# Second attention of a two-layer transformer kernel: from four computed blocks of scores to three, with a mean of values for the fourth

## The chip, the cores and the metric

The kernel runs on one core of one Trainium2 chip. The metric is the device time of the whole program in microseconds (us): one launch that computes both layers for 1024 tokens (4 batches of 256). Three runs of the kernel before gave 768.05, 763.34 and 770.48 us.

## The reference, cut to what matters

The program is two layers, each an attention and a feed-forward layer that both read the same normalized input and are added to the residual. The change touches the attention of the second layer:

```
xn = _layernorm(x, axis=-1)
x = x + _L1_attn_ref(xn, Wq, Wk, Wv, Wo) + _L1_ffn_ref(xn, w_gate_up, w_proj)

# _L1_attn_ref, 16 heads of 16 columns, T = 256
q = (x @ Wq).reshape(B, T, H, Dh)
k = (x @ Wk).reshape(B, T, H, Dh)
v = (x @ Wv).reshape(B, T, H, Dh)
scores = jnp.einsum('bthd,bshd->bhts', q, k)
mask = jnp.tril(jnp.ones((T, T), dtype=scores.dtype))
scores = scores * mask
attn = jax.nn.softmax(scores / T ** 0.5, axis=-1)
out = jnp.einsum('bhts,bshd->bthd', attn, v).reshape(B, T, H * Dh)
return out @ Wo
```

The mask multiplies. A masked score is 0, not minus infinity, so a masked key still has the weight exp(0 - m) / sum in the softmax, and its value still counts. The `_L1_ffn_ref` is a gated layer with ternary weights (64 values to a scale) and an RMS norm on the hidden values.

## The kernel before, in words

All matmuls that must be near fp32 exact are done in a rounded type (F32R) as sums of products of high and low parts: `three` (L181) issues high times high, high times low and low times high. The high part is a cast, usually on ScalarE, and the low part is a subtraction, usually on VectorE. `L.XTh` and `L.XTl` are the transposed, normalized input in this form, `[128, 2, 1024]`.

Stages in order: `first_projection`, `latent_attention` (the first attention, which already works on 384 of 512 columns; its cast is L767, its low half L690, its context L625), `routed_experts`, `shared_expert`, and then for the second layer `second_norm` (L1889), `second_projection` (L1444), `ternary_ffn` (L1747) and `second_attention` (L1495). Each stage is one block: all engines meet at its end. Within a block every engine has its own program, in order, and the engines meet only at semaphores. Nothing is planned at run time; the order on each engine is the loop as written.

`second_norm`: VectorE computes mean and variance and scales (L150), PE transposes, ScalarE and VectorE split into high and low. GpSimd meanwhile makes the low halves of the query, key and value weights (L1919).

`ternary_ffn`: 16 pieces of hidden values. PE makes gate and up (L1782, L1783), ScalarE the silu, VectorE the product, ScalarE its cast and its square, VectorE the low half, GpSimd the sum of squares. Then PE does eight down projections (L1815, L1817), with 16 small matmuls against ones behind the second (L1824) for the norms; VectorE scales each result into the residual (L1872). SP's transfers of queries and keys run under it.

`second_attention`: a unit is one head of one batch, u = 16 b + h, 64 units. For each unit:
- PE `scores(u)` (L1577): two matmuls, 128 queries each against 256 keys, into `s_ps`.
- VectorE `mask(u)` (L1681): two operations that multiply by the mask and by 1/16 and give the row's maximum; `negate(u)` (L1689) makes the exponential's bias, two numbers a row.
- ScalarE `exp(u)` (L1648): two exponentials with their sums, in place in `sm` (four buffers).
- VectorE `invert(u)` (L1693), GpSimd `tensor_mul` (L1743): the normalized weights `pn` (three buffers).
- PE `turn(u)` (L1587): four transposes of 128x128 into `t_ps`.
- ScalarE `probs_hi(u)` (L1655) and VectorE `probs_lo(u)` (L1698): high and low parts of 512 columns.
- PE `context(u)` (L1601): four matmuls, two blocks of keys times two parts, which add to `c_ps`. Four heads share a `c_ps`: `vz` holds the values in zero-padded windows, so that each head writes its own 32 rows (16 for the high, 16 for the low part).

Every fourth unit the context is split (`context_hi` L1660, `context_lo` L1702). Once a batch PE does `output(b)` (24 matmuls), VectorE `add_out(b)`, SP the store, and `values(b + 1)` (12 matmuls) makes the next batch's values, which `values_hi` (L1639) and `values_lo` (L1712) put into `vz`.

The loops run over steps. In step s PE does scores s, turn s-5, context s-7; ScalarE probs_hi s-6, exp s-2; VectorE mask s-1, invert s-3, negate s-1, probs_lo s-6. `output` of a batch follows context at step 25, 41, 57 and so on, `values(b + 1)` comes at step 10, 26, 42. `values(0)` comes ahead of the loop on PE, and its splits ahead of the loops on ScalarE and VectorE. GpSimd first sets both `vz` to zero (L1739) and then normalizes unit after unit. The mask table `tril` and the output weights are fetched by SP at the start of the stage (L1550, L1551), and VectorE waits for both before its first operation.

## Time and profile before

| what | us |
|---|---|
| three runs | 768.05, 763.34, 770.48 (median 768.05) |
| span of the profiled execution, first to last instruction | 764.0 |
| PE busy | 644.1 (84%) |
| VectorE (DVE) busy | 558.6 (73%) |
| ScalarE (ACT) busy | 491.3 (64%) |
| GpSimd (POOL) busy | 351.9 (46%) |
| second_norm, from the last down projection before it | from 545 |
| ternary_ffn | from 574 |
| second_attention | from 628.3 to the end |

The profile gives no time of its own for the profiled execution beside its span. The busy shares are means over seven stages with different limits; in the second attention the shares are far higher than these. PE's busy time takes in overlapping, pipelined matmuls.

### The profile page before, as it was taken

Reading aid. Unit: us, or ns where it says so; the run is one execution under the profiler, and the core shown is the slowest. Engines: PE = TensorE matmul, PEld = TensorE weight load, DVE = VectorE, ACT = ScalarE, POOL = GpSimd, SP = SyncE. Lnnn points to the kernel's source line nnn. Section 1 sums busy time; section 2 is a strip of 40 time slices with the busy share of each in tenths; the row PEclk is TensorE's granted clock in tenths of the full one; section 3 lists DMA queues with packets and bytes.
Section 4 is the critical chain, followed back from the end, with each engine's and each line's share of the span. In section 5 each row is a group of like instructions: output and inputs, shape, how many; then the busy total and the mean of one; then the engine's idle time right before and its main releaser. Section 6 shows DMA issues by size and latency. Waiting matters only on the chain. (4 is left out here: it accounts for less than half of the span.)

```text
span 764.0 us, 13196 instructions
## 1 busy us (share of the span) xinstructions
PE 644.1 (84%) x3894; PEld 561.7 (74%) x3894; DVE 558.6 (73%) x1495; ACT 491.3 (64%) x1277; POOL 351.9 (46%) x269
## 2 busy tenths in 40 slices
PE   3679999998999967878978769698689887999997
PEld 3658888988988855767866656586657685887876
DVE  5767876766767756899898939858535627889885
ACT  3637777976977858756866636233237706889885
POOL 0333544544544601457665664515106617456553
PEclk9669999999999997989999989799779996899999
DMA  9042033032010124534444372101049980000000
GB/s 310 28 161 107 2 122 120 9 115 73 2 66 16 35 98 121 170 106 126 140 132 131 103 252 80 28 15 35 1 181 150 122 106 35 1 15 1 15 15 15
DMA packets 39494, 64.21 MB, mean 84 GB/s; under 512 B 2944, under 2 KB 30336, under 8 KB 39424
## 3 DMA queue, kind: packets, MB, share of 16 engines
q1 hardware_dynamic: 37888, 59.18, 27.5%
q0 software_dynamic: 1536, 4.20, 1.7%
q8 instruction: 32, 0.52, 0.3%
q14 instruction: 38, 0.31, 0.1%
HBM read 50.00 MB, written 13.37 MB: 83 GB/s over the span
## 5 line engine op out<-in xcount | busy, mean ns | idle before, releaser
L1242 POOL TENSOR_TENSOR rw2l<-raw,rw2h 128x1024 fp32r<-128x1024 f32 x23 | 62.3, 2709 | 87.1 <-ACT rw2h L1158 86.4
L1743 POOL TENSOR_TENSOR pn<-sm,rs 128x512 f32<-128x512 f32 x64 | 66.5, 1042 | 49.6 <-DVE rs L1693 36.2
L842 POOL TENSOR_TENSOR qt<-qt,bt 64x512 f32<-64x512 f32 x32 | 41.2, 1287 | 75.8 <-DVE qt L708 74.6
L1199 DVE TENSOR_TENSOR rw1l<-raw,rw1h 128x1024 fp32r<-128x1024 f32 x46 | 69.5, 1514 | 4.8 <-ACT rw1h L1153 4.0
L1648 ACT ACTIVATE sm<-sm,nm 128x256 f32<-128x256 f32 x128 | 64.4, 509 | 2.3 <-DVE nm L1689 2.3
L845 POOL TENSOR_TENSOR ql<-qt,qh 128x512 fp32r<-128x512 f32 x32 | 41.2, 1289 | 34.6 <-ACT qh L804 34.6
L183 PE MATMUL rd_ps<-rw2h,ath 128*128 128x256 f32 x92 | 29.8, 324 | 25.3 <-DVE y L1213 25.1
L690 DVE TENSOR_TENSOR ptl<-t_ps,pth 128x384 fp32r<-128x384 f32 x64 | 35.7, 558 | 20.9 <-ACT pth L767 18.1
L1681 DVE CUSTOM_DVE_ANT_0 sm<-s_ps,tril 128x256 f32<-128x256 f32 x128 | 49.8, 438 | 0.4 <-PE s_ps L1577 0.3
L1153 ACT CAST rw1h<-raw 128x1024 fp32r x46 | 47.3, 1065 | 4.2 <-PEq L115 4.2
L767 ACT CAST pth<-t_ps 128x384 fp32r<-128x384 f32 x64 | 30.4, 475 | 27.8 <-PE t_ps L614 27.2
L1158 ACT CAST rw2h<-raw 128x1024 fp32r<-128x1024 f32 x23 | 24.2, 1054 | 36.7 <-PE rd_ps L185 36.3
L1698 DVE TENSOR_TENSOR ptl<-t_ps,pth 128x512 fp32r<-128x512 f32 x64 | 44.2, 690 | 3.7 <-ACT pth L1655 3.2
L1587 PE MATMUL t_ps<-consts,pn 128*128 128x128 f32 x256 | 43.8, 296 | 3.6 <-DVE ptl L1698 2.8
L1655 ACT CAST pth<-t_ps 128x512 fp32r<-128x512 f32 x64 | 37.5, 586 | 13.6 <-PE t_ps L1587 13.5
L183 PE MATMUL o_ps<-wvh,cxh 128*128 128x256 f32 x128 | 38.0, 297 | 8.3 <-DVE cxl L685 8.3
L183 PEld LDWEIGHTS rd_ps<-rw2h,ath 128*128 128x128 f32 x92 | 19.9, 216 | 30.7 <-issue 30.0
L1601 PE MATMUL c_ps<-pth,vz 128*128 128x256 f32 x128 | 40.0, 333 | 0.2 <-DVE ptl L1698 0.2
L1577 PE MATMUL s_ps<-ks,qs 48*128 48x256 f32 x128 | 34.3, 352 | 5.1 <-DVE mx L1681 5.0
L1587 PEld LDWEIGHTS t_ps<-consts,pn 128*128 128x128 f32 x256 | 28.6, 147 | 13.1 <-issue 6.7
L751 ACT ACTIVATE sm<-sm,least 128x128 f32<-128x128 f32 x64 | 25.8, 403 | 17.0 <-DVE least L666 16.9
L185 PE MATMUL o_ps<-wvh,cxl 128*128 128x256 f32 x128 | 36.7, 287 | 0.0
(299 smaller groups left out, 2518.9 us busy)
## 6 DMA issues: line engine op xcount, KB each, us to landing
raw<-in_w SPq DMA_DIRECT2D x23, 512.0 KB, 3.9
raw<-in_w SPq DMA_DIRECT2D x8, 1024.0 KB, 7.0
pk<-in_pairs SPq DMA_DIRECT2D x8, 960.0 KB, 4.8
qs<-heads SPq DMA_DIRECT2D x6, 512.0 KB, 17.0
ks<-heads SPq DMA_DIRECT2D x6, 512.0 KB, 39.8
expert_rows<-zero SPq DMA_DIRECT2D x1, 2944.0 KB, 16.3
xg<-expert_rows SPq DMA_DIRECT2D x23, 128.0 KB, 2.3
expert_results<-y SPq DMA_DIRECT2D x23, 128.0 KB, 1.7
```

The costliest lines, as they stand in the source:

```text
L183: nc.tensor.matmul(out, wh, xh, start=start, stop=False, skip_group_check=True)
L842: nc.gpsimd.tensor_add(qt[a % 2][rows, :], qt[a % 2][rows, :], bt[b % 2][rows, :]).then_inc(q_added, 1)
L845: nc.gpsimd.tensor_sub(ql[p % 2][:, j, c * CH:(c + 1) * CH], qt[a % 2][:], qh[p % 2][:, j, c * CH:(c + 1) * CH]).then_inc(q_lo, 1)
L1153: nc.scalar.copy(w1h[i % 2][:, :, m].unsqueeze(1), L.raw1[:, bass.ds(e, 1), :, m]).then_inc(w1_hi, 1)
L1199: nc.vector.tensor_sub(w1l[i % 2][:, :, m].unsqueeze(1), L.raw1[:, bass.ds(e, 1), :, m], w1h[i % 2][:, :, m].unsqueeze(1)).then_inc(w1_lo, 1)
L1242: nc.gpsimd.tensor_sub(w2l[i % 2][:], raw2[i % 2][:], w2h[i % 2][:]).then_inc(w2_lo, 1)
L1587: mm = nc.tensor.transpose(t_ps[u % 2][:, k, r * P:(r + 1) * P], pn[u % 3][:, r, k * P:(k + 1) * P], CN[:, C_ID:C_ID + P])
L1601: mm = nc.tensor.matmul(c_ps[g % 2][:], v, part[u % 3][:, k, :], start=(h % 4 == 0 and k == 0 and i == 0), stop=(h % 4 == 3 and k == 1 and ...
L1648: ins = nc.scalar.activation(ex[u % 4][:, r, :], sm[u % 4][:, r, :], ACT.Exp, bias=nm[i][:, r:r + 1], accum_out=sums[i][:, r:r + 1])
L1681: ins = nc.vector.tensor_tensor_reduce(out=sm[u % 4][:, r, :], in0=s_ps[u % 2][:, r, :], in1=tril[:, r * S:(r + 1) * S], scale=S ** -0.5, ...
L1698: nc.vector.tensor_sub(ptl[u % 3][:], t_ps[u % 2][:], pth[u % 3][:]).then_inc(pt_lo, 1)
L1743: nc.gpsimd.tensor_mul(pn[u % 3][:], ex[u % 4][:], rs[u % 4][:].unsqueeze(2).broadcast_to([P, 2, S])).then_inc(normed, 1)
```

## The change

The 256 x 256 scores of a unit are four blocks of 128 x 128. The block of queries 0 to 127 against keys 128 to 255 is masked entirely, so its scores are 0 whatever the keys are. All 128 keys then have the same weight, and their part of the output is that weight times the sum of their values. The change subtracts from every token of a batch the mean `xbar` of the normalized input over the batch's late half (tokens 128 to 255), before the value projection. The values are then relative to the mean value of the late keys, `vbar`, and the late block adds nothing for the early queries but to the softmax's sum. As weights sum to 1, `vbar` is added back once to the context. So three blocks remain: 384 columns instead of 512 in the masks, exponentials, normalization, transposes, splits and context matmuls.

The masked keys' part of the sum, 128 exp(-m), is made by one more column, which holds log 128: the exponential runs over 129 columns. `mask` of the early block now has a maximum that starts from 0.

Unit order and step distances are the same. `sm` is two buffers instead of four and the exponential writes to `ex`, four buffers of its own, so `mask(u)` waits for the exponential of unit u-2 (before: for the normalization of u-4), and `exp(u)` for the normalization of u-4. There are two reciprocals instead of one. `values(0)` moves from ahead of the loop to step 5 on PE, and its splits to step 6. GpSimd centres the input: four operations of 512 columns for batch 0 ahead of the memsets, and for batch b + 1 one after each of the normalizations of units 16b + 2 to 16b + 5. `values(b)` waits for it.

The diff, cut to its core:

```diff
@@ second_attention
+        LIVE = 3 * P
+        sm = [L.sb(f"sm1_{i}", [P, LIVE + 2], ctx=ctx) for i in range(2)]
+        ex = [L.sb(f"ex1_{i}", [P, LIVE + 2], ctx=ctx) for i in range(4)]
+        pn = [L.sb(f"pn1_{i}", [P, LIVE], ctx=ctx) for i in range(3)]
+        xcf = L.sb("xcf", [P, KD, S], ctx=ctx)
+        xch, xcl = ([L.sb(f"{name}{i}", [P, KD, S], F32R, ctx=ctx) for i in range(2)] for name in ("xch", "xcl"))
...
                 def values(b):
                     wait(pe, added, b - 1)
+                    pe.wait_ge(centred, b + 1)
...
-                            mm = three(nc, x_ps[b % 2][:, r * D:(r + 1) * D], L.XTh[:, k, x], L.XTl[:, k, x],
+                            mm = three(nc, x_ps[b % 2][:, r * D:(r + 1) * D], xch[b % 2][:, k, x], xcl[b % 2][:, k, x],
...
-                        mm = nc.tensor.matmul(s_ps[u % 2][:, r, :], qs[r0:r0 + 48, g, q],
-                                              ks[r0:r0 + 48, g, b * S:(b + 1) * S], start=True, stop=True,
+                        mm = nc.tensor.matmul(s_ps[u % 2][:, r, 0:(r + 1) * P], qs[r0:r0 + 48, g, q],
+                                              ks[r0:r0 + 48, g, b * S:b * S + (r + 1) * P], start=True, stop=True,
...
-                    for k in range(2):
-                        for r in range(2):
-                            mm = nc.tensor.transpose(t_ps[u % 2][:, k, r * P:(r + 1) * P],
-                                                     pn[u % 3][:, r, k * P:(k + 1) * P], CN[:, C_ID:C_ID + P])
+                    for i, part in enumerate((2, 0, 1)):
+                        mm = nc.tensor.transpose(t_ps[u % 2][:, i * P:(i + 1) * P],
+                                                 pn[u % 3][:, part * P:(part + 1) * P], CN[:, C_ID:C_ID + P])
...
-                            mm = nc.tensor.matmul(c_ps[g % 2][:], v, part[u % 3][:, k, :],
+                            mm = nc.tensor.matmul(c_ps[g % 2][:, k * P:S], v,
+                                                  part[u % 3][:, k * S:S + k * P],
...
-                values(0)
                 for step in range(U + 12):
                     if 0 <= step < U:
                         scores(step)
+                    if step == 5:
+                        values(0)
...
@@ ScalarE
-                values_hi(0)
                 def exp(u):
                     act.wait_ge(negated, u + 1)
+                    wait(act, normed, u - 3)
                     i = u % 4
-                    for r in range(2):
-                        ins = nc.scalar.activation(ex[u % 4][:, r, :], sm[u % 4][:, r, :], ACT.Exp, bias=nm[i][:, r:r + 1],
-                                                   accum_out=sums[i][:, r:r + 1])
-                    ins.then_inc(exped, 1)
+                    nc.scalar.activation(ex[i][:, 0:S], sm[u % 2][:, 0:S], ACT.Exp, bias=nm[i][:, 0:1],
+                                         accum_out=sums[i][:, 0:1])
+                    nc.scalar.activation(ex[i][:, S:LIVE + 1], sm[u % 2][:, S:LIVE + 1], ACT.Exp, bias=nm[i][:, 1:2],
+                                         accum_out=sums[i][:, 1:2]).then_inc(exped, 1)
...
-                    nc.scalar.copy(pth[u % 3][:], t_ps[u % 2][:]).then_inc(pt_hi, 1)
+                    nc.scalar.copy(pth[u % 3][:], t_ps[u % 2][:, 0:LIVE]).then_inc(pt_hi, 1)
...
-                    nc.scalar.copy(cxh[g % 4][:], c_ps[g % 2][:]).then_inc(cx_hi, 1)
+                    nc.scalar.activation(cxh[g % 4][:], c_ps[g % 2][:], ACT.Identity,
+                                         bias=L.vbar[:, g % 4, g // 4:g // 4 + 1]).then_inc(cx_hi, 1)
...
                 for step in range(U + 12):
+                    if step == 6:
+                        values_hi(0)
...
@@ VectorE
                 def mask(u):
                     dve.wait_ge(scored, u + 1)
-                    wait(dve, normed, u - 3)
-                    for r in range(2):
-                        ins = nc.vector.tensor_tensor_reduce(
-                            out=sm[u % 4][:, r, :], in0=s_ps[u % 2][:, r, :],
-                            in1=tril[:, r * S:(r + 1) * S], scale=S ** -0.5, scalar=-3.0e38,
-                            op0=ALU.mult, op1=ALU.max, accum_out=mx[u % 4][:, r:r + 1])
-                    ins.then_inc(masked, 1)
+                    wait(dve, exped, u - 1)
+                    nc.vector.tensor_tensor_reduce(
+                        out=sm[u % 2][:, 0:S], in0=s_ps[u % 2][:, 1, :], in1=tril[:, S:2 * S], scale=S ** -0.5,
+                        scalar=-3.0e38, op0=ALU.mult, op1=ALU.max, accum_out=mx[u % 4][:, 0:1])
+                    nc.vector.tensor_tensor_reduce(
+                        out=sm[u % 2][:, S:LIVE], in0=s_ps[u % 2][:, 0, 0:P], in1=tril[:, 0:P], scale=S ** -0.5,
+                        scalar=0.0, op0=ALU.mult, op1=ALU.max, accum_out=mx[u % 4][:, 1:2]).then_inc(masked, 1)
...
-                    nc.vector.reciprocal(rs[u % 4][:], sums[u % 4][:]).then_inc(inverted, 1)
+                    nc.vector.reciprocal(rs[u % 4][:, 0:2], sums[u % 4][:, 0:1].broadcast_to([P, 2]))
+                    nc.vector.reciprocal(rs[u % 4][:, 2:3], sums[u % 4][:, 1:2]).then_inc(inverted, 1)
...
-                    nc.vector.tensor_sub(cxl[g % 4][:], c_ps[g % 2][:], cxh[g % 4][:]).then_inc(cx_lo, 1)
+                    nc.vector.scalar_tensor_tensor(out=cxl[g % 4][:], in0=c_ps[g % 2][:],
+                                                   scalar=L.vbar[:, g % 4, g // 4:g // 4 + 1], in1=cxh[g % 4][:],
+                                                   op0=ALU.add, op1=ALU.subtract).then_inc(cx_lo, 1)
...
+                for i in range(2):
+                    nc.vector.memset(sm[i][:, LIVE:LIVE + 2], float(np.log(P))).then_inc(filled, 1)
                 dve.wait_ge(w_landed, 32)
-                values_lo(0)
                 for step in range(U + 12):
+                    if step == 6:
+                        values_lo(0)
...
@@ GpSimd
+                def centre(b, i):
+                    x = slice(b * S, (b + 1) * S)
+                    wait(pool, centring, 3 * b + i)
+                    if i == 0:
+                        wait(pool, centred, b)
+                        nc.gpsimd.tensor_sub(xcf[:], L.XTh[:, :, x],
+                                             L.xbar[:, :, b:b + 1].broadcast_to([P, KD, S])).then_inc(centring, 1)
+                    elif i == 1:
+                        nc.gpsimd.tensor_add(xcf[:], xcf[:], L.XTl[:, :, x]).then_inc(centring, 1)
+                    elif i == 2:
+                        wait(pool, v_done, b - 1)
+                        nc.gpsimd.tensor_copy(xch[b % 2][:], xcf[:]).then_inc(centring, 1)
+                    else:
+                        nc.gpsimd.tensor_sub(xcl[b % 2][:], xcf[:], xch[b % 2][:]).then_inc(centred, 1)
+
+                for i in range(4):
+                    centre(0, i)
                 for i in range(2):
                     nc.gpsimd.memset(vz[i][:].bitcast(F32), 0.0).then_inc(vz_zero, 1)
...
-                    nc.gpsimd.tensor_mul(pn[u % 3][:], ex[u % 4][:],
-                                         rs[u % 4][:].unsqueeze(2).broadcast_to([P, 2, S])).then_inc(normed, 1)
+                    nc.gpsimd.tensor_mul(pn[u % 3][:].rearrange("p (i c) -> p i c", c=P),
+                                         ex[u % 4][:, 0:LIVE].rearrange("p (i c) -> p i c", c=P),
+                                         rs[u % 4][:].unsqueeze(2).broadcast_to([P, 3, P])).then_inc(normed, 1)
+                    if u % H1 in (2, 3, 4, 5) and u // H1 + 1 < B:
+                        centre(u // H1 + 1, u % H1 - 2)
@@ ternary_ffn, PE, among the down projections
+                    if t == 2:
+                        pe.wait_ge(xbar_ready, 1)
+                        for g in range(H1 // 4):
+                            for k in range(KD):
+                                mm = nc.tensor.matmul(vb_ps[:, g, :], L.wvz[:, k, g, :], L.xbar[:, k, :],
+                                                      start=(k == 0), stop=(k == KD - 1), skip_group_check=True)
+                        mm.then_inc(vbar_done, 1)
@@ ternary_ffn, VectorE, at its start
+                for part, x in zip(tail, (L.XTh, L.XTl)):
+                    late = x[:].rearrange("p k (b s) -> p k b s", b=B)[:, :, :, P:S]
+                    nc.vector.tensor_reduce(part[:], late, AX.X, ALU.add).then_inc(part_sum, 1)
+                dve.wait_ge(part_sum, 2)
+                nc.vector.tensor_add(tail[0][:], tail[0][:], tail[1][:]).then_inc(part_sum, 1)
+                dve.wait_ge(part_sum, 3)
+                nc.vector.tensor_scalar(L.xbar[:], tail[0][:], 1.0 / P, None, ALU.mult).then_inc(xbar_ready, 1)
@@ ternary_ffn, VectorE, at its end
+                dve.wait_ge(vbar_done, 1)
+                nc.vector.tensor_copy(L.vbar[:], vb_ps[:])
@@ second_norm, GpSimd
+                nc.gpsimd.memset(L.wvz[:], 0.0).then_inc(cleared, 1)
                 for i, (hi, lo, j) in enumerate(parts):
                     pool.wait_ge(w_hi, i + 1)
                     nc.gpsimd.tensor_sub(lo[:], L.w_qkv[:, j], hi[:])
+                pool.wait_ge(cleared, 1)
+                for k in range(KD):
+                    nc.gpsimd.tensor_copy(
+                        L.wvz[:, k].rearrange("p g (j c) -> p (g j) c", c=2 * DH1)[:, :, 0:DH1],
+                        L.w_qkv[:, 2, k, :].rearrange("p (h c) -> p h c", c=DH1))
```

## Rows read from the trace of the kernel before

**Rows 1.** Busy time by stretch: start:end length, each engine, PEclk, DMA share, GB/s.

```profile
630.00:635.00 5.00, 1.61 (x13) 1.27 (x12) 1.47 (x7) 1.93 (x3) 5.00 (x2) 0.95 0.40 143
...
650.00:655.00 5.00, 5.00 (x23) 4.55 (x23) 2.79 (x9) 3.16 (x11) 1.95 (x2) 0.50 0.00 0
655.00:660.00 5.00, 5.00 (x35) 4.06 (x35) 3.82 (x17) 4.13 (x14) 1.78 (x2) 1.00 0.00 0
660.00:670.00 10.00, 9.91 (x68) 8.12 (x69) 10.00 (x47) 10.00 (x36) 6.55 (x7) 1.00 0.01 3
```

**Rows 2.** Order of time, VectorE, one unit: start, duration, operation, count, idle before.

```profile
701.33 0.41 DVE L1681 CUSTOM_DVE_ANT_0 sm<-s_ps,tril 128x256 f32<-128x256 f32 x1
...
702.02 0.16 DVE L1693 RECIPROCAL rs<-sums 128x2 f32<-128x2 f32 x1
...
702.13 0.17 DVE L1689 TENSOR_SCALAR nm<-mx 128x2 f32<-128x2 f32 x1
...
702.21 0.69 DVE L1698 TENSOR_TENSOR ptl<-t_ps,pth 128x512 fp32r<-128x512 f32 x1
...
702.82 0.41 DVE L1681 CUSTOM_DVE_ANT_0 sm<-s_ps,tril 128x256 f32<-128x256 f32 x1
...
704.64 0.41 DVE L1681 CUSTOM_DVE_ANT_0 sm<-s_ps,tril 128x256 f32<-128x256 f32 x1
```

**Rows 3.** Order of time, ScalarE: the casts of two neighbouring units.

```profile
700.74 0.59 ACT L1655 CAST pth<-t_ps 128x512 fp32r<-128x512 f32 x1
...
702.23 0.59 ACT L1655 CAST pth<-t_ps 128x512 fp32r<-128x512 f32 x1
```

**Rows 4.** Order of time, PE: the transposes of a unit and its first context matmul.

```profile
703.05 0.63 PE L1587 MATMUL t_ps<-consts,pn 128*128 128x128 f32 x4
...
703.43 0.36 PE L1601 MATMUL c_ps<-pth,vz 128*128 128x256 f32 x1
```

**Rows 5.** The chain of waits: first scores after the batch seams (start, duration).

```profile
681.45 0.43 PE s_ps L1577 x2
...
710.34 0.43 PE s_ps L1577 x2
```

**Rows 6.** Order of time at the stage's start, by engine; first, a row of the transfers.

```profile
tril<-in_tril SPq DMA_DIRECT2D x1, 256.0 KB, 4.1
...
628.29 8.67 POOL L1739 MEMSET vz<- 128x5120 f32 x2 [19.78 <-POOLq L1785]
638.39 4.16 POOL L1743 TENSOR_TENSOR pn<-sm,rs 128x512 f32<-128x512 f32 x4 [1.43 <-DVE rs L1693]
...
634.97 2.01 DVE L1689 TENSOR_SCALAR nm<-mx 128x2 f32<-128x2 f32 x1
...
639.21 0.24 DVE L1689 TENSOR_SCALAR nm<-mx 128x2 f32<-128x2 f32 x1
...
633.41 1.28 ACT L1648 ACT_TABLE_LOAD   x1
...
643.37 1.11 PE L1587 MATMUL t_ps<-consts,pn 128*128 128x128 f32 x4
...
645.99 1.11 PE L1587 MATMUL t_ps<-consts,pn 128*128 128x128 f32 x4
```

**Rows 7.** Groups of instructions, first attention, 384 and 128 columns: busy, mean ns | idle.

```profile
L690 DVE TENSOR_TENSOR ptl<-t_ps,pth 128x384 fp32r<-128x384 f32 x64 | 35.7, 558 | 20.9 <-ACT pth L767 18.1
...
L767 ACT CAST pth<-t_ps 128x384 fp32r<-128x384 f32 x64 | 30.4, 475 | 27.8 <-PE t_ps L614 27.2
...
L625 PE MATMUL c_ps<-ptl,c 128*128 128x128 f32 x64 | 17.7, 277 | 0.0
```

**Rows 8.** Order of time in the second norm, VectorE and GpSimd.

```profile
548.87 2.39 DVE L150 TENSOR_SCALAR xn<-XR,mv,rstd 128x256 f32<-128x256 f32 x4
...
548.88 1.26 POOL L1919 TENSOR_TENSOR wv_l<-w_qkv,wv_h 128x512 fp32r<-128x512 f32 x1
```

**Rows 9.** Order of time in the ternary layer, PE.

```profile
612.75 1.84 PE L1824 MATMUL n_ps<-ones,acc_sq 128*128 128x2 f32 x16
```

22 lines of the change are left out of this document (13 added, 9 removed).

## The prediction

> **What bounds the kernel now.** The change lives in the second attention, the last 136 us of a 764.0 us span, so I read that stage: first the busy time of the engines by stretch, then the order of time of one unit (one head of one batch; 64 in all) on each engine, then the chain of waits for the batches, then the start of the stage.
>
> From 660 on, VectorE and ScalarE are busy 10.00 of 10.00 us and PE 9.91 [rows 1]. One unit takes 1.49 us on VectorE: two masks 0.69, reciprocal 0.11, negation 0.08, low half 0.61, then the next mask, with nothing between. Every fourth unit the low half of the context makes it 1.82 [rows 2], so a group of four is 3 x 1.49 + 1.82 = 6.29. ScalarE has the same period, from one cast to the next, and is full too [rows 3]. PE starts four transposes at 703.05, four context matmuls at 703.43, and its two score matmuls stand ahead [rows 4]; its wait inside a unit is small. So three engines are nearly level, and VectorE leads. One batch is 710.34 - 681.45 = 28.89 [rows 5], of which 4 x 6.29 = 25.2 is groups and 3.7 the output and value projections between batches.
>
> The start of the stage is slow for other reasons. GpSimd zeroes the two value buffers until 636.96; the first negation on VectorE, two numbers wide, lasts 2.01 us and ends with that memset; the first normalization starts at 638.39, and a unit then takes 2.62 us on PE (643.37 to 645.99) [rows 6], since the granted clock is 0.50 until 655 (the 1.2 GHz level; 2.4 after), after a stretch from 630 to 635 in which PE was busy 1.61 of 5.00 us [rows 1].
>
> **Part by part.**
>
> *A unit in the steady stretch.* The same two operations of the first attention at 384 columns measure 475 and 558 ns [rows 7] against 0.59 and 0.69 at 512 [rows 3, 2]: 128 columns are worth 0.11 on ScalarE and 0.13 on VectorE. VectorE: 1.49 - 0.13 (mask) - 0.13 (low half) + 0.04 (a second reciprocal; a small operation here takes 0.08 to 0.11, and part of it hides in the 0.11 that the negation already waits) = 1.27. ScalarE: 1.49 - 0.11 (cast) - 0.11 (exponential; the one extra column is nothing) = 1.27. PE: one transpose less, 0.38 / 4 = 0.10, and two context matmuls at 128 columns. A narrow matmul of this type takes 277 ns in the first attention, less than the 0.36 of the wide one here [rows 7, 4], but the weight load in front stays, so I take 0.06 for both; the score matmul I cost at nothing, its load too stays. PE: at most 1.32. The context's low half becomes a three-operand form, 0.40 in place of 0.33. Group: 4 x 1.27 + 0.40 = 5.48 on VectorE, 5.3 on PE and on ScalarE; taken 5.5. The batch becomes 28.89 - 4 x 0.79 = 25.7, or 0.20 less a unit. The 57 units that run at full clock save **11.3** (8 to 12.5: the upper end has PE's slack intact, the lower one loses 0.06 a unit to three engines within 4% of each other).
>
> *Two score buffers for four, and a mask that waits for the exponential two units back.* Loop: masks 0.55, reciprocals and negation 0.33, perhaps a cast in front on ScalarE 0.37, exponentials 1.0: 2.3 of two periods, 2.7. It fits, so nothing; see the rivals.
>
> *Centring on GpSimd*, four operations of 128x512 a batch. A normalization of that size is 1.04 [rows 6], a subtraction into the rounded type 1.26 [rows 8]; I take 1.15 each. Batch 1's lie in the slow start and are hidden by PE's low clock. Those of batches 2 and 3 follow four normalizations of 0.8 each, so GpSimd needs 1.95 for a unit that otherwise takes 1.37. That alone would be taken up by buffers. But a negation issued while GpSimd is in an operation ends with that operation: 2.01 us behind the memset, 0.24 instead of 0.17 behind a normalization (639.21, normalization ending 639.43) [rows 6]. Today it falls in the gap before the normalization; with GpSimd filled it falls inside a centring operation, and VectorE, the bounding engine, stands for some 0.7 us. Four a batch, 2.8, less what the wait for the output swallows, two batches: **+4.5** (0 to 5.6: at zero the lag is all absorbed). The Trainium skill ("SBUF — State Buffer", SBUF: two separate sides) says that VectorE and GpSimd share one port pair as an exclusive lock, held for a whole instruction; it would make the stand certain, and the rows agree, 2.01 us being the rest of the memset.
>
> *The start of the stage.* Until now GpSimd began with the memsets; now the centring of batch 0, 4 x 1.15 = 4.6, comes ahead of them. Say the stage begins at 630.3 (below; before 628.29). Memsets run from 634.9 to 643.7. The mask table lands 4.1 us after its issue [rows 6], so mask 0 is at about 634.9, its negation is held to the end of the first memset, the next one to the end of the second, 643.7. Mask 3 must wait for exponential 1: 645.3. Then scores 5, and behind them on PE, in order, the value projection that used to run while everything waited anyway: 12 matmuls, at the low clock 0.21 each (0.12 at full), 2.6 us. First transposes about 649, and queued behind the projection are also ScalarE's next cast and exponential. Two short steps and a full one at about 2.3 (2.62 less 0.21 for a transpose and 0.1) follow: transposes of unit 3 at 654.5, before 645.99. That is +8.5, 2.0 of it from before the stage. PE's steady load starts some 8 us later, so I let the clock return near 662 instead of 655; more work is done per low-clock microsecond, and at equal unit the lag is **+7.2** (4.9 if the clock returned at 655 in any case; 9.5 if at 665).
>
> *Before the stage* (in those 7.2). The end of the ternary layer: eight small matmuls between the down projections, on a PE that VectorE waits for. Sixteen such take 1.84 [rows 9], so 0.9, plus 0.1 for the refill and 0.1 for the copy after the last sum: 1.1 (0.9 to 1.3). The sums over late tokens on VectorE (2 x 1024 columns at 0.13 for 128, and two small steps: 2.5) lie under ScalarE's table load and PE's first hidden matmuls, for which VectorE waits, and what is late is caught up in the rounds behind, which PE sets; were that cover gone, it would be 2.5. In the norm: two copies on GpSimd behind the low halves. Four scale operations on VectorE take 2.39 us there, begun just ahead of a GpSimd subtraction of 1.26 [rows 8]; the copies, 256 columns each and so half of 1.04 to 1.26, would hold the ones behind it: +0.9 (0 to 1.2). The memset of the padded weights, 1/10 of the 8.67, lies in GpSimd's wait for ScalarE: nothing.
>
> *The tail.* The last unit's transpose, casts and contexts are shorter: **-0.4**.
>
> Sum: 7.2 - 11.3 + 4.5 - 0.4 = 0.0. On the profiled span of 764.0 that is 764.0; the median of three runs is 768.05, 4 above it, and the prediction is made on the median: **768**.
>
> **Rivals.**
> 1. *The start and the centring cost less* (0.23). The clock returns with little delay (+4.9) and the centring is swallowed by buffers and by the output's wait (+0.5): 4.9 - 11.3 + 0.5 - 0.4 = -6.3, and with the upper saving -7.5 to -9: 760. For it: VectorE is idle some microseconds at each batch's seam, which is where the centring falls; before, the clock returned in the middle of an even load. Against: the first rows of negation.
> 2. *The mask-exponential loop closes* (0.19). Place: the wait of the mask on the exponential two units back. It decides once mask, negation, wait for the cast and exponentials exceed two periods of 1.37; my estimate is 2.3 and lacks the hand-overs and ScalarE's order, where a cast may itself wait for PE. At 3.0 the period is 1.5 and the 11.3 are gone, but not the other terms: 768 + 10 = 778. For it: ScalarE is full, so no delay there is caught up. Against: 0.4 us of room.
> 3. *Table reloads* (0.03). The cast of the context becomes an activation with a bias. If its table were another than the exponential's, 16 pairs of loads would come, at 1.28 each [rows 6]: +41, 809. The Trainium skill ("ScalarE: Activation LUTs", Table sets: the hidden batching unit) has identity in every set, by which this costs nothing.
> 4. Narrow matmuls running slower per column than wide ones would cost PE 0.3 a unit; the row of the first attention excludes it. That blocks aren't saved at all is excluded by the code.
>
> **How the numbers follow.** Forecast (no change that can be told): 0.52, its own range 762 to 774. One per cent, 7.7 us, is about what these runs tell from nothing (they spread over 7). Rival 1 puts half of its chance beyond 1% faster; a forecast with low terms adds some: faster 0.22. Rivals 2 and 3, and 4.5 with 9.5 and only 8 saved (+5 or more), give slower 0.19. Same 0.59. The range runs from rival 1 to rival 2: 758 to 778.
>
> **What would show it.** Masks of neighbouring units 1.27 to 1.4 apart in the steady stretch (rival 2: 1.5, with VectorE idle before the mask, released by the exponential). Transposes of unit 3 near 654, the first of all near 649, and a granted clock of 0.50 until about 662. Negations of 0.5 us and more behind centring operations in batches 1 and 2 (GpSimd's pass over units 2 to 5); if they are short, that term was wrong. The stage beginning 2 us later. The prediction fails low if PE comes back to full clock at 655 and negations stay at 0.17; it fails high if the period stays above 1.45.

## The result and the profile after

The kernel after takes **769.0 us** (median of 20 runs, 763.9 to 775.2) against 767.2 for the kernel before (20 runs, 763.1 to 770.5). The ratio is 1.004, 95% interval 1.0023 to 1.0058: about 3 us, 0.4%, slower (the medians are 1.8 apart, the means 2.6). The forecast was no change, 768. The time lies in the range, but the difference is clear of noise, and it has to be explained why 128 fewer columns in so many operations give nothing.

The profiled execution took 771.4 us, 2.3 above its median; its span is 769.2 (before 764.0). So the two profiles are some 5 apart, 2 to 3 us more than the kernels are: what follows from single rows of about that size has to be held against the other runs. The busy time by stretch, second attention (columns as in [rows 1]):

```profile
640.00:650.00 10.00, 4.54 (x16) 3.73 (x17) 7.02 (x27) 3.73 (x16) 7.60 (x5) 0.50 0.00 0
650.00:660.00 10.00, 8.36 (x40) 6.59 (x39) 8.60 (x35) 7.64 (x25) 6.93 (x8) 0.67 0.00 0
660.00:670.00 10.00, 10.00 (x52) 8.73 (x53) 7.15 (x43) 6.72 (x26) 3.79 (x5) 0.69 0.01 2
670.00:680.00 10.00, 9.62 (x68) 8.15 (x67) 9.65 (x61) 10.00 (x40) 5.80 (x7) 1.00 0.00 1
680.00:690.00 10.00, 8.66 (x54) 7.74 (x54) 9.34 (x43) 7.44 (x27) 8.87 (x10) 0.84 0.01 2
...
700.00:710.00 10.00, 9.63 (x67) 8.16 (x68) 9.65 (x63) 10.00 (x41) 6.08 (x8) 1.00 0.02 4
710.00:720.00 10.00, 8.66 (x66) 7.68 (x65) 9.28 (x40) 6.48 (x24) 7.77 (x9) 1.00 0.00 0
```

Read the PE column and PEclk. Before, full clock came at 655 and PE was busy 9.91 by 660 [rows 1]. Now PE has 4.54 of 10 from 640 on, the clock is mixed until 670, and in each stretch with centring (680, 710) PE falls to 8.66 while GpSimd is at 8.87 and 7.77. In the first the clock falls as well, to 0.84.

The start of the stage, in order of time (several engines):

```profile
631.27 1.04 POOL L1763 TENSOR_TENSOR xcf<-XTh,xbar 128x512 f32<-128x512 f32 x1 [21.37 <-POOLq L1828]
...
635.61 8.67 POOL L1776 MEMSET vz<- 128x5120 f32 x2
...
635.90 0.42 DVE L1691 CUSTOM_DVE_ANT_0 sm<-s_ps,tril 128x256 f32<-128x256 f32 x1 [4.48 <-DMA tril<-in_tril]
...
636.57 7.73 DVE L1701 TENSOR_SCALAR nm<-mx 128x2 f32<-128x2 f32 x1
...
644.34 0.51 ACT L1654 ACTIVATE ex<-sm,nm 128x256 f32<-128x256 f32 x1 [11.80 <-DVE nm L1701]
...
650.49 0.84 PE L1593 MATMUL t_ps<-consts,pn 128*128 128x128 f32 x3
...
655.62 0.52 PE L1593 MATMUL t_ps<-consts,pn 128*128 128x128 f32 x3 [0.75 <-DVE ptl L1711]
```

The negation of two numbers lasts 7.73 us, from 636.57 to the end of both memsets (before 2.01 [rows 6]); the first exponential waits for it. From 631.2 to 646 little else happens.

The steady stretch, VectorE and the ScalarE activation of a context:

```profile
704.53 0.56 DVE L1711 TENSOR_TENSOR ptl<-t_ps,pth 128x384 fp32r<-128x384 f32 x1
705.00 0.41 DVE L1691 CUSTOM_DVE_ANT_0 sm<-s_ps,tril 128x256 f32<-128x256 f32 x1
...
705.75 0.56 DVE L1711 TENSOR_TENSOR ptl<-t_ps,pth 128x384 fp32r<-128x384 f32 x1
...
705.92 0.46 ACT L1668 ACTIVATE cxh<-c_ps,vbar 128x256 fp32r<-128x256 f32 x1
...
706.41 0.48 DVE L1715 SCALAR_TENSOR_TENSOR cxl<-c_ps,vbar,cxh 128x256 fp32r<-128x256 f32 x1
...
706.81 0.41 DVE L1691 CUSTOM_DVE_ANT_0 sm<-s_ps,tril 128x256 f32<-128x256 f32 x1
```

A unit is 1.22 us (one low half `ptl` to the next), down from 1.49 [rows 2]. Masks at 705.00 and 706.81 are 1.81 apart where a context comes, so a group is 3 x 1.22 + 1.81 = 5.47, down from 6.29. In the steady stretch the group is as short as forecast. The centring in the loop:

```profile
680.86 1.05 POOL L1763 TENSOR_TENSOR xcf<-XTh,xbar 128x512 f32<-128x512 f32 x1
...
682.65 1.28 POOL L1766 TENSOR_TENSOR xcf<-xcf,XTl 128x512 f32<-128x512 f32 x1
...
681.13 0.79 DVE L1701 TENSOR_SCALAR nm<-mx 128x2 f32<-128x2 f32 x1
...
682.99 0.96 DVE L1701 TENSOR_SCALAR nm<-mx 128x2 f32<-128x2 f32 x1
...
686.63 1.02 DVE L1701 TENSOR_SCALAR nm<-mx 128x2 f32<-128x2 f32 x1
```

Three negations a batch end with a centring operation and take 0.79, 0.96 and 1.02 instead of 0.15. The first attention, untouched, has the same rows as before (558 and 475 ns).

### The profile page after: what moved, and what is told of

The parts are those of the page before. It is cut to its first block and busy times, and to the rows that moved or that the text cites. A ratio compares the mean times of both kernels' runs of the same rounds, so it can differ in the third digit from the quotient of the medians.

```text
span 769.2 us, 13259 instructions
## 1 busy us (share of the span) xinstructions
PE 637.9 (83%) x3846; PEld 558.5 (73%) x3846; DVE 559.5 (73%) x1566; ACT 481.1 (63%) x1277; POOL 357.9 (47%) x288
## 5 line engine op out<-in xcount | busy, mean ns | idle before, releaser
L1199 DVE TENSOR_TENSOR rw1l<-raw,rw1h 128x1024 fp32r<-128x1024 f32 x46 | 71.4, 1555 | 4.8 <-ACT rw1h L1153 3.9
L1780 POOL TENSOR_TENSOR pn<-ex,rs 128x384 f32<-128x384 f32 x64 | 52.9, 828 | 47.1 <-DVE rs L1706 41.7
L690 DVE TENSOR_TENSOR ptl<-t_ps,pth 128x384 fp32r<-128x384 f32 x64 | 35.7, 558 | 21.5 <-ACT pth L767 18.6
L767 ACT CAST pth<-t_ps 128x384 fp32r<-128x384 f32 x64 | 30.4, 475 | 27.7 <-PE t_ps L614 27.1
L1584 PE MATMUL s_ps<-ks,qs 48*128 48x128 f32 (+1 forms) x128 | 33.6, 346 | 14.2 <-DVE mx L1695 13.2
L1654 ACT ACTIVATE ex<-sm,nm 128x256 f32<-128x256 f32 x64 | 32.8, 512 | 15.0 <-DVE nm L1701 14.7
L1593 PE MATMUL t_ps<-consts,pn 128*128 128x128 f32 x192 | 36.0, 299 | 6.6 <-DVE ptl L1711 5.9
L1663 ACT CAST pth<-t_ps 128x384 fp32r<-128x384 f32 x64 | 30.5, 476 | 13.1 <-PE t_ps L1593 12.4
L1691 DVE CUSTOM_DVE_ANT_0 sm<-s_ps,tril 128x256 f32<-128x256 f32 x64 | 33.8, 528 | 6.1 <-DMA tril<-in_tril 4.5
L751 ACT ACTIVATE sm<-sm,least 128x128 f32<-128x128 f32 x64 | 25.8, 403 | 17.3 <-DVE least L666 17.3
L1711 DVE TENSOR_TENSOR ptl<-t_ps,pth 128x384 fp32r<-128x384 f32 x64 | 35.5, 555 | 0.9 <-ACT pth L1663 0.6
L184 PE MATMUL o_ps<-wvl,cxh 128*128 128x256 f32 x128 | 36.1, 282 | 0.0
L1607 PE MATMUL c_ps<-pth,vz 128*128 128x256 f32 (+1 forms) x128 | 36.0, 302 | 0.1
```

Of the source, the lines that this page charges most:

```text
L184: nc.tensor.matmul(out, wh, xl, start=False, stop=False, skip_group_check=True)
L1199: nc.vector.tensor_sub(w1l[i % 2][:, :, m].unsqueeze(1), L.raw1[:, bass.ds(e, 1), :, m], w1h[i % 2][:, :, m].unsqueeze(1)).then_inc(w1_lo, 1)
L1593: mm = nc.tensor.transpose(t_ps[u % 2][:, i * P:(i + 1) * P], pn[u % 3][:, part * P:(part + 1) * P], CN[:, C_ID:C_ID + P])
L1607: mm = nc.tensor.matmul(c_ps[g % 2][:, k * P:S], v, part[u % 3][:, k * S:S + k * P], start=(h % 4 == 0 and k == 0 and i == 0), stop=(h % 4 ...
L1691: nc.vector.tensor_tensor_reduce(out=sm[u % 2][:, 0:S], in0=s_ps[u % 2][:, 1, :], in1=tril[:, S:2 * S], scale=S ** -0.5, scalar=-3.0e38, o ...
L1711: nc.vector.tensor_sub(ptl[u % 3][:], t_ps[u % 2][:, 0:LIVE], pth[u % 3][:]).then_inc(pt_lo, 1)
```

## The experiments

The table has all runs that the text speaks of. Time is the ratio to the kernel before, with its 95% interval. The other columns, in us, are read from each trace as starts of instructions: `pn` is the first normalization and "unit 10" is the low half `ptl` of unit 10, both counted from the issue of `tril`; then the stretches between low halves of units 10, 22, 38, 54 and 63, and from there to the end; "clock" is when the granted clock is back at 1.00 for good (but for a short later fall in some), counted like the first two. A range behind a ratio is its interval.

| run | ratio | pn | unit 10 | 10-22 | 22-38 | 38-54 | 54-63 | end | clock |
|---|---|---|---|---|---|---|---|---|---|
| before | 1 | 9.7 | 35.4 | 22.6 | 28.9 | 28.2 | 11.4 | 8.8 | 26 |
| after | 1.0040 | 14.6 | 41.6 | 23.2 | 27.3 | 25.3 | 9.8 | 10.2 | 35 |
| e1 no loop centring | 0.9995 (0.997-1.002) | 14.6 | 41.6 | 20.4 | 26.1 | 25.3 | 9.8 | 8.8 | 35 |
| e2 blocks alone | 0.9827 (0.979-0.986) | 10.3 | 33.9 | 20.1 | 25.6 | 24.3 | 9.6 | 8.6 | 26 |
| e4 values first | 1.0037 (1.001-1.006) | 14.6 | 38.6 | 23.2 | 30.0 | 25.3 | 9.8 | 8.8 | 32 |
| e9 additions alone | 1.0015 (0.999-1.004) | 9.7 | 33.3 | 22.6 | 28.9 | 27.9 | 11.5 | 8.8 | 21 |
| e3 no negation | 0.9897 (0.986-0.993) | 12.6 | 35.4 | 20.2 | 25.8 | 24.7 | 9.7 | 8.7 | 28 |
| e10 centring early | 0.9944 (0.992-0.997) | 10.3 | 36.3 | 20.4 | 26.1 | 25.3 | 9.8 | 8.8 | 28 |
| e12 plain context | 0.9995 (0.997-1.002) | 14.6 | 41.5 | 21.4 | 26.9 | 24.7 | 9.6 | 8.6 | 35 |
| e6 zeroing elsewhere | 0.9941 (0.992-0.996) | 7.9 | 34.9 | 21.7 | 27.3 | 25.0 | 9.8 | 8.8 | 28 |
| e7 both | 0.9923 (0.989-0.995) | 7.7 | 34.7 | 20.2 | 25.8 | 24.8 | 9.7 | 8.8 | 28 |
| e11 all three | 0.9906 (0.988-0.993) | 7.7 | 34.7 | 20.2 | 25.8 | 24.8 | 9.7 | 8.8 | 28 |
| e5 before, no negation | 0.9936 (0.991-0.996) | 8.2 | 33.6 | 22.1 | 28.4 | 27.4 | 11.5 | 8.8 | 25 |
| e8 before, both | 0.9948 (0.992-0.998) | 8.3 | 30.6 | 22.1 | 28.4 | 27.4 | 11.5 | 8.8 | 18 |
| e13 centre(0) early | 0.9970 (0.995-0.999) | 10.3 | 36.2 | 21.6 | 27.3 | 25.3 | 9.8 | 10.2 | 28 |
| e14 all, values first | 0.9865 (0.983-0.990) | 8.4 | 32.2 | 20.2 | 25.8 | 24.8 | 9.7 | 8.7 | 25 |

The stage of before and of e9 is the same code, yet unit 10 comes at 35.4 and 33.3, by the clock alone. A difference of about 2 us in that column says nothing by itself.

**What the blocks are worth, and what stands outside the stage.** e2 keeps the three blocks and drops centring, mean and additions, with `values(0)` ahead of the loop, so it leaves the late keys' part of the early queries' context out; e9 is the kernel before with only the additions in the norm and the ternary layer. The core of e2, against after:

```diff
-                    pe.wait_ge(centred, b + 1)
...
-                            mm = three(..., xch[b % 2][:, k, x], xcl[b % 2][:, k, x],
+                            mm = three(..., L.XTh[:, k, x], L.XTl[:, k, x],
...
-                for i in range(4):
-                    centre(0, i)
```

> The changed kernel's 384-column loop alone: no centring, no mean of values, values from the uncentred input with the first projection ahead of the loop as before, nothing added in the norm and the ternary layer. The late keys' part of the early queries' context is left out. Theory A (the narrower loop saves what was forecast, and the costs are in what surrounds it): batch to batch 25.3 us for 28.9, 10 to 12 us below the kernel before, about 756, ratio 0.985. Rival B (the tighter wait of mask on exponential, or the seams, eat the saving): at most 6 us, 761 or more, ratio 0.992 or more. Rival C (PE stays at the low clock longer at the start, whatever is added): turn of unit 3 as early as before but the clock back only near 666.

> The kernel before with only what the change adds ahead of the stage: the memset and the two copies on GpSimd in the norm, the sums over late tokens, the eight mean matmuls and the copy of the result in the ternary layer; its output is that of the kernel before. By the prediction +2.0 us. Theory A (a row that counts 16 for eight matmuls written was read as 16 matmuls, so the eight new ones cost 1.85 and not 0.9): +2.5 to 3, 770, ratio 1.0035. Rival B (PE's additions are hidden behind VectorE's, or the copies in the norm delay nothing): at most +1, 768, ratio 1.001.

e2 gave 753.1, 13 us less than before; e9 767.2 against 766.2, about 1 us, not told from nothing. So the cost is the centring and what goes with it: 16 us between e2 and after. The parts measured below (7 for the centring, 3.5 for the context's form, 1 ahead of the stage, nothing for the order alone) give some 12; each is uncertain by about 2, and where the other 4 lie is not shown.

**The centring in the loop.** In e1 batches 1 to 3 read the centred input of batch 0:

```diff
-                    if u % H1 in (2, 3, 4, 5) and u // H1 + 1 < B:
-                        centre(u // H1 + 1, u % H1 - 2)
```

> The changed kernel without the centring of batches 1 to 3 (the twelve GpSimd operations between the normalizations); their values are made from batch 0's centred input, so this part of the computation is left out. Theory A (the centring costs by negations that VectorE cannot finish while GpSimd is in an operation): batches 1 and 2 each lose 2 to 2.5 us less, and the start of the stage a little less too, so 4 to 5 us below the changed kernel, about 765, ratio to the kernel before 0.997; all negations of the steady stretch at 0.15 us. Rival B (the lag is taken up by the buffers and by the wait for the output at the seam): less than 1 us below the changed kernel, 769, ratio 1.003.

766.9, 0.45% below after, some 3.5 us, between the two theories. The batch 22-38 goes from 27.3 to 26.1, so the centring costs 1.2 a batch; 10-22 goes from 23.2 to 20.4, which holds a fall of the clock too (in e13, which centres in the loop but has no such fall, it is 21.6: again 1.2 above e1). The stretch 38-54 is shorter than 22-38 also without centring, 25.3 in e1, as it has no value projection in it; it is no measure of what the centring costs.

The centring of batch 1 falls into the slow start. e12 (below) has it, e1 has not, and in both the clock stays at 0.50 until 35 us into the stage. e12 first, then e1:

```profile
655.73 1.04 DVE L1700 TENSOR_SCALAR nm<-mx 128x2 f32<-128x2 f32 x1
...
657.60 0.90 PE L1593 MATMUL t_ps<-consts,pn 128*128 128x128 f32 x3
...
655.00:668.00 13.00, 13.00 (x54) 11.27 (x54) 10.51 (x46) 8.14 (x29) 8.58 (x9) 0.50 0.01 2
```

```profile
657.71 0.90 PE L1593 MATMUL t_ps<-consts,pn 128*128 128x128 f32 x3
...
655.00:668.00 13.00, 13.00 (x54) 11.30 (x54) 9.22 (x45) 8.15 (x29) 4.76 (x6) 0.50 0.00 1
```

The negation is held in e12, 1.04, but PE is full in both, the transposes of unit 3 start 24.1 us into the stage in both, and unit 10 comes at 41.5 and 41.6. Batch 1's centring costs nothing there.

**Order at the start.** e4 puts `values(0)` and its splits back ahead of the loops:

```diff
+                values(0)
                 for step in range(U + 12):
...
-                    if step == 5:
-                        values(0)
```

> The changed kernel with the first value projection and its two splits ahead of the loops again. Theory A (of the start's 6 us, the projection at the low clock in front of the first transposes costs 2.6, and the held negations the rest): the first transposes come near 16 us after the start of the stage for 19.2, unit 6 about 2 us earlier than in the changed kernel, 767.5, ratio 1.000. Rival B (everything at the start waits for GpSimd's memsets anyway, and the projection fills idle time): no gain, 769 to 770; and by a third reading the exponentials queued behind the split, which waits for the first memset, make it slower by 1 to 2 us.

770.1: nothing gained, as its rival had it. Unit 10 comes 3.0 sooner, and 22-38 takes 2.7 longer, with the granted clock down from 714 to 720: given back. e13 and e10 move centring ahead into the ternary layer, where GpSimd has time: e13 that of batch 0, e10 that of all batches. The centred input takes the memory that `pth` and `ptl` had, and these get their own; that this matters is not tested.

```diff
@@ ternary_ffn, GpSimd, e10 (e13: for b in range(1))
+                pool.wait_ge(xbar_ready, 1)
+                for b in range(B):
...
+                    nc.gpsimd.tensor_sub(L.xcl[b][:], xcf, L.xch[b][:]).then_inc(centring, 1)
@@ second_attention, GpSimd
-                for i in range(4):
-                    centre(0, i)
```

> Kernel after, only the centring of batch 0 moved ahead into the ternary layer; the centring of the other batches stays in the loop, the memsets and the negation stay where they are. Moving all of it gave 762.6 against 769.0 for after. Theory (the 3.8 us of centring ahead of the memsets delay everything at the start, and the rest of the 6.4 is the loop's centring, 3.4): unit 10 some 4 to 5 sooner than after, batches as in after with 27.3, 764.5 to 766.5. Rival (the order at the start is given back at the first seam by a lower clock, as when values(0) was moved ahead in after): 768 to 770, with a batch of 30.

> The changed kernel with all four batches centred by GpSimd in the ternary layer, behind its sums of squares, where it was idle for some 22 us; the centred input lies in the space of the gate and up weights. The negation, the memsets and the order of the stage stay. Theory A (a start 4.2 us late on GpSimd and held negations in batches 1 and 2): first normalization 10.7 us after the stage's start for 15.1, no negation above 0.2 us in batches 1 and 2, 7 to 8 us below the changed kernel, 761, ratio 0.9925. Rival B (the start is set by the projection moved behind unit 5 and by PE's clock): 3.4 us of centring alone, 766, ratio 0.999.

e13 gave 764.1, e10 762.6. Unit 10 is at 36.2 in both, 5.4 sooner than after, and the first seam keeps its clock: 21.6 for 23.2. The four operations of batch 0 ahead of the memsets are thus the largest part of what the centring costs, 0.7% or 5.4 us. Moving the rest adds 2 (the intervals overlap), which agrees with 1.2 a batch for batches 2 and 3. Both keep the negation and the memsets, whose removal gives more, as the next runs show.

**The negation and the memsets.** e3 lets the mask scale by -1/16 and the exponential by -1. The row's maximum of the negated scores is then minus its smallest score, and it serves as the bias with no `negate`. The softmax is the same number, but its exponentials are now 1 or more instead of 1 or less: with a wide spread of scores in a row they can overflow. e6 zeroes `vz` on ScalarE and VectorE.

```diff
@@ e3
-  ... in1=tril[:, S:2 * S], scale=S ** -0.5, ...
+  ... in1=tril[:, S:2 * S], scale=-S ** -0.5, ...
-  ... ACT.Exp, bias=nm[i][:, 0:1], ...
+  ... ACT.Exp, bias=mx[i][:, 0:1], scale=-1.0, ...
...
-                    nc.vector.memset(sm[i][:, LIVE:LIVE + 2], float(np.log(P))).then_inc(filled, 1)
+                    nc.vector.memset(sm[i][:, LIVE:LIVE + 2], -float(np.log(P))).then_inc(filled, 1)
...
@@ e6
-                    nc.gpsimd.memset(vz[i][:].bitcast(F32), 0.0).then_inc(vz_zero, 1)
+                nc.scalar.copy(vz[0][:]..., zt[:].broadcast_to([P, 2 * 4 * 4 * (P + 32)])).then_inc(vz_zero, 1)
+                nc.vector.memset(vz[1][:].bitcast(F32), 0.0).then_inc(vz_zero1, 1)
```

> The changed kernel without the negation: the mask multiplies by -1/16, so its maximum is minus the row's smallest score and serves as the exponential's bias as it stands (scale -1); the softmax is the same. Nothing else moves: GpSimd still centres and zeroes at the start and centres in the loop. Theory A (GpSimd's operations hurt by holding the negation): masks and exponentials of the first units go ahead while GpSimd zeroes, first transposes near 14 us after the start of the stage for 19.2 (GpSimd's first normalization stays at 13 to 15), centring costs under 1 us a batch, 7 to 9 us below the changed kernel, 761, ratio 0.993. Rival B (GpSimd's own lag is what costs): only the 0.06 us of the negation a unit, 766, ratio 0.999.

> The changed kernel with the two value buffers zeroed by ScalarE (the first) and by VectorE (the second) while both wait for the mask table; GpSimd only centres batch 0 at the start. Theory A: GpSimd is free after 4.3 us of the stage, the first negation is not held for 7.7 us, first transposes near 12 us after the start for 19.2, 6 to 8 us below the changed kernel, 762, ratio 0.994. Rival B (the low clock after an idle PE sets the start, whatever GpSimd does): 2 to 3 us, 766.

e3 gave 759.6, 1.4% less than after, e6 762.5. VectorE and GpSimd in e3, with the memsets under way:

```profile
636.25 8.66 POOL L1774 MEMSET vz<- 128x5120 f32 x2
...
637.09 0.42 DVE L1691 CUSTOM_DVE_ANT_0 sm<-s_ps,tril 128x256 f32<-128x256 f32 x1
...
638.90 0.16 DVE L1705 RECIPROCAL rs<-sums 128x2 f32<-128x2 f32 x1
...
644.88 1.61 POOL L1778 TENSOR_TENSOR pn<-ex,rs 128x384 f32<-128x384 f32 x2
```

Masks and reciprocals take their usual 0.42 and 0.16 inside the memsets. Of these operations only the negation is held by GpSimd, and without it three units have their reciprocals (638.90, 639.78, 640.71) when GpSimd comes free. In the loop, two windows of e13 (which has the held negations) and two of e3 (which has the centring, but no negation):

```profile
670.00:680.00 10.00, 8.48 (x61) 7.13 (x60) 9.90 (x50) 9.11 (x33) 8.32 (x10) 1.00 0.01 2
...
700.00:710.00 10.00, 8.66 (x65) 7.62 (x63) 9.30 (x43) 7.40 (x27) 8.87 (x10) 1.00 0.01 2
```

```profile
670.00:680.00 10.00, 9.79 (x70) 8.33 (x69) 9.40 (x53) 10.00 (x40) 8.09 (x10) 1.00 0.00 0
...
700.00:710.00 10.00, 9.89 (x75) 8.80 (x74) 7.94 (x43) 7.16 (x29) 8.80 (x10) 1.00 0.01 2
```

GpSimd is as full in both (8.3, 8.9 and 8.1, 8.8); PE is 1.2 to 1.3 of 10 less busy in e13. e3 also has a shorter unit, so the windows alone do not prove it; e7 and e11 below do. Both are without negation, one with the centring in the loop and one without, and their stretches from unit 10 on are the same. So the centring costs the loop nothing but the negations that it holds.

e7 joins e3 and e6, and e11 adds e10's edit.

> Kernel after without the negation (VectorE keeps the minimum of the negated scores' maximum as it is, the exponential runs with scale -1) and with the value buffers zeroed by ScalarE and VectorE instead of GpSimd. Alone, the first gave 759.6 and the second 762.5, against 769.0. Theory (both lift the same stand of VectorE at the start: the negation held until GpSimd's memsets end, and the normalizations that wait for the memsets): the gains of 9.4 and 6.5 overlap; the negation's own 64 x 0.08 and the held ones in the loop come only with the first, so 754 to 757, first transposes no later than 15 us into the stage. Rival (the two are separate costs): they add, 769 - 16 = 753 or less.

> Kernel after without the negation, with the zeroing moved off GpSimd, and with the centring of all batches moved ahead into the ternary layer. Theory (the three blocks are worth 13 us and what ate it is the centring, the memsets and the held negation in one place): 750 to 754, the loop's batches with 25.3 or less each, no stretch at low clock after the start. Rival (PE's clock at the start and the added work before the stage set a floor): 756 or more.

e7 gave 760.0, e11 759.6: above their theories. Once the negation is out, neither the memsets nor the centring cost anything that can be told. The gains overlap, and the number is that of e11's rival, a floor at 756 or more.

**Controls on four blocks.** e5 and e8 are the kernel before with e3's edit, and with e3's and e6's.

> Kernel before (four blocks) without the negation: a control for how much of that gain has nothing to do with the change. Before, the negation was held 2 us behind one memset, and costs 0.08 of the 1.49 in each unit on VectorE, which PE and ScalarE nearly match. Theory: 2 to 5 us less than before, 761 to 764. Rival (it is hidden by PE and ScalarE): 766, no change. If instead it gains the 9.4 it gained in the kernel after, the held negation is no cost of the change.

> Kernel before (four blocks) without the negation and with the zeroing moved to ScalarE and VectorE: the four-block counterpart of the run with both. Theory: GpSimd's first normalization may come some 2 us sooner, 760 to 764; the three-block kernel with both beats it by 6 to 8. Rival (the start is what was wrong with either kernel): it comes within 2 of the three-block kernel with both.

762.8 and 762.1, each some 4 to 5 us better than before. So part of e3's gain has nothing to do with three blocks: about 0.6% of 1.4%. And e7 beats e8, the same edits on four blocks, by 2 us only, with overlapping intervals: from unit 10 to 63 it is 9 us shorter, but its unit 10 comes 4.1 later, 34.7 for 30.6, with the clock at 28 for 18, and its stage begins 2.6 later in the profile (in the totals e9 has 1 us for what is added before the stage).

**What holds the start then.** e14 is e11 with `values(0)` ahead of the loop, as in e4's diff.

> The kernel with all three edits (no negation, zeroing moved off GpSimd, all centring in the ternary layer), and values(0) with its splits back ahead of the loop. In the three-edit kernel unit 10 is reached 34.7 us into the stage and the granted clock returns 28 us into it; the four-block kernel with the same edits reaches unit 10 at 30.6 and has its clock back at 18. Theory (what is left of the start's cost is the move of values(0) behind scores 5, which takes early work from PE and puts 12 matmuls ahead of the first transposes): unit 10 at 31 or sooner, 754 to 757, some 4 below the three-edit kernel. Rival (the late clock comes from three blocks giving PE less work in each unit): unit 10 at 33.5 to 35, 758 to 760.

**756.8**, 1.35% below before: the best of the full kernels, ahead of the four-block one with the same care (0.9948), their intervals apart. Here three blocks win, by 0.8%. Unit 10 is at 32.2, between theory and rival, and the time is where the theory had it. But its interval touches e11's, so that the place of `values(0)` makes the difference between the two is likely and not shown. In its trace ScalarE and VectorE zero the buffers while `tril` is awaited:

```profile
631.27 4.46 ACT L1639 CAST vz<-zt 128x5120 fp32r<-128x5120 f32 x1 [15.33 <-DVE zt L1733]
...
632.27 4.33 DVE L1734 MEMSET vz<- 128x5120 f32 x1 [1.03 <-issue]
```

**The context's correction.** e12 splits the context as before, without adding the mean:

```diff
-                    nc.scalar.activation(cxh[g % 4][:], c_ps[g % 2][:], ACT.Identity, ...
+                    nc.scalar.copy(cxh[g % 4][:], c_ps[g % 2][:]).then_inc(cx_hi, 1)
...
-                    nc.vector.scalar_tensor_tensor(out=cxl[g % 4][:], in0=c_ps[g % 2][:], ...
+                    nc.vector.tensor_sub(cxl[g % 4][:], c_ps[g % 2][:], cxh[g % 4][:]).then_inc(cx_lo, 1)
```

> The changed kernel with the context's high part a plain cast and its low part a two-operand subtraction, as before; the mean of values is not added back, which is left out of the result. Theory A (the activation with a bias, 0.46 us for 0.37, and the three-operand form, 0.48 for 0.41, cost at the end of every group of four, where VectorE waits for ScalarE): a group's last step 1.65 us for 1.81, 2.5 to 4 us below the changed kernel, 766, ratio 0.999. Rival B (0.07 a group as forecast): 1 us, ratio 1.003.

766.5, 0.45% or 3.5 us below after. In e12, ScalarE and VectorE:

```profile
700.39 0.36 ACT L1668 CAST cxh<-c_ps 128x256 fp32r<-128x256 f32 x1
...
700.78 0.42 DVE L1714 TENSOR_TENSOR cxl<-c_ps,cxh 128x256 fp32r<-128x256 f32 x1 [0.15 <-ACT cxh L1668]
```

0.36 and 0.42 for 0.46 and 0.48. Both lie on VectorE's path, which waits for `cxh`. The last step of a group is 1.65 instead of 1.81, 0.16 a group, seen as 24.7 for 25.3 in 38-54 (0.15 a group), 2.4 over 16 groups. In the profiles the rest lies with the clock at the first seam and at the end, which e12 does not have low; with a difference of 3.5 and intervals of this width that is no more than a likely account.

## Why the prediction missed

Set against the marks of the table, its terms and the profiles give:

| stretch | forecast | measured |
|---|---|---|
| before the stage | +2.0 | +3.0 (e9 in the totals: +1, within noise) |
| start to unit 10 (5.2, less 0.8 saved by units 7 to 10) | +4.4 | +6.2 |
| 10-22 (-2.4 +2.25 centring) | -0.15 | +0.6 |
| 22-38 (-3.2 +2.25) | -0.95 | -1.6 |
| 38-54 | -3.2 | -2.9 |
| 54-63 | -1.8 | -1.6 |
| end | -0.4 | +1.4 |
| sum | -0.1 | +5.1 |

The measured sum is that of two profiles. The kernels are 2 to 3 us apart, so some of it is scatter between executions. The first row is open to this above all: in before, e5 and e8, whose code up to the stage is the same, `tril` is issued at 628.7, 634.9 and 630.2.

- **The start: the step that failed is the clock.** Up to unit 3's transposes the working holds: 655.62 against 654.5, the stage having begun 0.9 later than taken (631.2, not 630.3). "Its negation is held to the end of the first memset, the next one to the end of the second" was wrong, but without cost: one negation was held through both, and mask 3 came at 646.34 (645.3, plus the 0.9). Then the clock, taken back "near 662", stayed low until 666.5 but for 652.5 to 656: 10.9 us after unit 3's transposes, where the forecast had 7.5 and before had 9.0. In 3.4 us PE does 1.5 units at 2.3 instead of 2.8 at 1.22, which is 1.6 us of the 1.8 that this row misses. It is no accident of one execution: in e1 and e12 full clock comes some 10.7 us after unit 3's transposes, and unit 10 is at 41.6 and 41.5. Before is less sure (e9 has 33.3 for 35.4), by which the miss would be larger. Why the clock returns so late, with PE 13.00 of 13.00 busy from 655 to 668 in e1 and e12, stays open.
- **Batch 1's centring** was costed at nothing, "hidden by PE's low clock". Two negations are held there in after, at 653.97 and 658.68, for 1.04 each, and PE stands 0.75 ahead of 655.62; but e12 against e1 shows no loss by unit 10 (41.5 and 41.6). The term was right.
- **A new fall of the clock at the first seam**, 687 to 690, was not forecast: 10-22 lost instead of gaining. e13, with the same code in this stretch and full clock, needs 21.6 for 23.2, so the fall costs 1.6. It shows in after and e4 alone. PE is busy 8.66 of 10 there, but so it is at after's second seam and at e13's (700 to 710), at full clock. Why it falls in the one and not in the others stays open.
- **The context** was taken to add 0.40 to a group's last step; it adds 1.81 - 1.22 = 0.59. Of this e12 gives 0.16 to the form, since ScalarE's activation is 0.10 longer and VectorE waits for it; without it the step adds 0.43. It is inside the measured loop rows above.
- **Centring in the loop** was mis-sized: 2.25 a batch was taken, the runs give 1.2 (27.3 in after and e13 for 26.1 in e1 and e10), so 2.4 for batches 2 and 3 and not 4.5. The held negations are there, three a batch and not four, 0.64 + 0.81 + 0.87 = 2.3 above their usual time; about half of that does not reach the batch; where it is taken up is not shown. The cause was right, the size almost double, and this error hides a part of the others.
- **Outside**: two errors that cancel. The eight mean matmuls take 1.85, not 0.9, since each is recorded as two (the 16 of [rows 9] are eight written ones as well). The norm's copies cost at most 0.15, not 0.9: VectorE's four scalings take 2.54 for 2.39. The totals of e9 show no loss from the sums either.

```profile
618.94 1.85 PE L1875 MATMUL vb_ps<-xbar,wvz 128*128 128x4 f32 x16
...
573.95 1.22 DVE L1905 TENSOR_REDUCE tail_sum<-XTh 128x8 f32<-128x1024 f32 x1
...
551.21 2.54 DVE L150 TENSOR_SCALAR xn<-XR,mv,rstd 128x256 f32<-128x256 f32 x4
```

- **Right**: a group at 5.48 (5.47), so rival 2's loop did not close, though the exact hit is luck: a unit was put at 1.27 and is 1.22, and the context's 0.40 is 0.59, two errors of 0.2 that cancel. The stage has one table load, at its start (631.25, 1.28), and none for the context, so not rival 3. The Trainium skill ("ScalarE: Activation LUTs", Table sets: the hidden batching unit) has it so, and the trace agrees. Of rival 1 the cheaper centring came, the cheaper start did not.
- **The end**, +1.4 in this profile, is a clock at 0.79 over its last 9 us (PEclk in the row below). Of the other three-block profiles only e13 has it, so little of it need be in the median:

```profile
760.00:769.00 9.00, 4.79 (x26) 4.44 (x25) 1.18 (x2) 0.47 (x1) 0.00 (x0) 0.79 0.10 31
```

The forecast of no change stood on a large gain and losses of the same size, 11 against 12. The gain came nearly as worked out, and the loop's centring cost half of what was taken, 2 us in the kernel's favour. What tipped the balance the other way were the clock's return, 1.8, and its new fall, 1.6: the first an estimate with no row behind it, the second no term at all. That the time of 769.0 is so near 768 is luck in part.

## What to carry to other kernels

Before GpSimd work is put near a loop in which VectorE leads, look for the small VectorE operations that its rows show to be held, and remove them: here folding the sign into the mask's and the exponential's scales took away what the centring cost in the loop and 9.4 us in all. It asks for scores whose spread in a row is small, as the exponentials are no longer bounded by 1. Work that must come ahead of a stage's first result belongs in the stage before, where its engine waits; what stands ahead of a memset on the same queue delays all that waits for the memset. When a change is measured at nothing, run its core alone: e2 showed 13 us that the totals hid. And two stretches are compared only when they hold the same work: 38-54 lacks the value projection that 22-38 has.

## What the runs showed that was not expected

- A VectorE operation of two numbers was held over the seam of two GpSimd memsets (636.57 to 644.30, second memset from 639.91), while one behind a centring operation was let go as the next normalization began (681.13 + 0.79; normalization from 681.86). The Trainium skill ("SBUF — State Buffer", SBUF: two separate sides) makes the shared port a lock held for a whole instruction, on VectorE's side for some forms only. The trace agrees on the forms: negation held, masks and reciprocals in e3 not. Over the two memsets VectorE did not get the port at the end of the first, so the hold was longer than one instruction; the measurement decides.
- The granted clock came back 26 us into the stage before, at 35 in after, e1 and e12, and at 28 in six runs with an eased start, at 18 in e8. Easing the start by some us moved it by seven or more; but e9, with before's own stage, had it at 21, so some 5 us of such a difference can be chance.
